# Maxima split at other heads, statistics a head later, sums cleared in the next stage, values read in one piece

## The chip, the cores and the metric

The kernel runs on one core of a Trainium2 chip. Its engines are TensorE (PE; its weight loads are shown apart as PEld), VectorE (DVE), ScalarE (ACT), GpSimd (POOL) and SyncE (SP), which here only issues transfers. The metric is the time of the whole program on the device in microseconds; the median of several runs is compared.

## The reference

Two transformer layers on 8 sequences. Each sequence is 256 image tokens of width 256 with 77 text tokens behind them, 333 rows in all; a batch of the kernel is one sequence. Everything is in float32.

```python
h = tok(x)                                   # token mixing of the image part: AFT with a local window, then a layer norm
h = concatenate([h, txt], axis=1)            # 8 x 333 x 256
h = h + attn0(layernorm(h))                  # 16 heads of 16; q, k, v, o are "holo" linears: w = amp * cos(phase)
h = h + ffn0(layernorm(h))                   # 64 experts, top 6, capacity 128 rows, and a shared expert
h = h + attn1(layernorm(h))                  # causal; q and k have a rotary part: gelu(concat([q_c, rope(q_r)]))
h = h + ffn1(layernorm(h))                   # 8 experts, top 2, and a shared expert

# each attention
s = einsum('bhqd,bhkd->bhqk', q, k) * 16 ** -0.5
out = einsum('bhqk,bhkd->bhqd', softmax(s), v)
# values of the second one
v = (gelu(x @ wkv + bkv) @ wv + bv)
```

## The kernel before, in words

The program is a row of stages with a barrier between them; within a stage each engine has its own program, in an order written out by hand, and waits on semaphores for the others. The stages and where they lie in the profiled execution:

1. The token stage (0 to about 142 us) makes the image part of `h`. POOL finishes each of the 8 images; SP stores its rows into `h` and after each writes an eighth of the experts' buffer `disp0` with empty rows. At its end SP waits for the last image's rows to be placed and then calls `clear_sums`, five transfers that write zeros into the sums and behind the output. POOL, behind its last image, sets the three rows of ones in `kst`. It also makes constants at the stage's start. VectorE computes the angles (`trig`) of the holo weights near its start.
2. `holo_qkv` (to about 242 us) makes q, k and v of layer 0. q and k are cut into three bf16 parts each (`Splitter`) and SP stores these to the array `split`.
3. The attention of layer 0, `attention_beside` with the side class `OutputRouteShare0` (242 to about 723 us).
4. The experts of layer 0 (about 759 to 985 us).
5. `rotary_qkv` (about 988 to 1124 us), with q and k in two rotations (w = 0 and 1), each of two products into `p_r`.
6. The causal attention of layer 1, the same function with `OutputRouteShare1` (1127 to about 1695 us), then the experts of layer 1 to the end.

**The attention.** `batch(it)` is a pipeline over the 8 sequences: it runs 16 heads, and for each head the scores of sequence `it` (TensorE, `a_ps`) with their row maxima (VectorE, `a_nmax`), the shifted scores and exponentials and the product with the values of sequence `it - 1`, and beside them a slice of the side work (output projection, routing, shared expert) of sequence `it - 2` or `it - 3`. The scores have one buffer of three tiles; TensorE may write a tile of the next head once VectorE has taken the maximum of it. A steady batch of layer 0 lasts about 52 us, one of layer 1 about 66 us.

The maxima go into the shifted scores as additional rows of the stack `qst`. For that they are cut into three bf16 parts and turned (`cut_maxima`), and SP brings them through memory: four stores to `rowmax`, a wait, one load back into `qst`. SP does this for half 0 (heads 0 to 7) and half 1 (heads 8 to 15) of a batch, and behind each half it issues the 12 loads of that half of the stacks `qst` and `kst` of the next sequence, once the shifted scores that read the old ones are made. The stack ring holds the sequences in use.

The side work comes in slices. The function `beside` gives head h of batch `it` slice h - 4 of sequence `it - 2` and slice h + 12 of sequence `it - 3`. In both side classes slice `SUM` adds the projection to `h` (VectorE) and takes the statistics of its rows; POOL makes the scale from them; slice `NORM` writes the normalized rows (VectorE), which TensorE turns. `SUM` falls on head 7, and the normalized rows are written at head 9 or 10.

**The rotary stage.** The values of a sequence are three tiles in `p_v`, which has two slots in one bank: TensorE makes tiles 0 and 1, VectorE adds the bias and writes them to `v`, then TensorE makes tile 2 in the first slot. VectorE takes them behind the residues of q and k.

Lines of before that matter: 108 to 111 the clears, 207 the prefill, 447 the ones, 863 the scores, 876 the shifted scores, 953 the exponentials, 997 the maxima, 1006 to 1014 the cut, 784 and 789 its stores and load, 696 the stack loads, 1287 and 1616 the sum of the side work in layer 0 and 1, 1291 and 1297 (1620 and 1626) its statistics, 1306 (1635) its normalized rows, 1197 (1532) their turning, 2015 the values' product and 2082 their addition, 2002 the rotations' products.

## Time and profile before

| | before |
|---|---|
| median of 3 runs | 2111.22 us (2107.78 to 2119.34) |
| profiled execution | 2118.45 us, span of the core 2116.6 us |
| mean granted clock of TensorE | 0.851 |
| TensorE products, weight loads | 83%, 59% of the span |
| VectorE, ScalarE, GpSimd | 45%, 28%, 27% |
| DMA engines, mean | 38.5% and 7.5% for the two kinds of queue |

The span runs from the first to the last instruction; the profiled execution's own time is 1.85 us more. A share of busy time is an average over stages with different limits. The granted clock is the speed at which TensorE may run, as a part of its full 2.4 GHz; half of it is 1.2 GHz.

### The profile page before, as it was taken

The page shows a single profiled execution, that of the slowest core. Times are in us where ns is not written, and L with a number is a line of the kernel's source. Part 1 is how long each engine was busy: PE and PEld are TensorE (multiplying, and loading weights), DVE is VectorE, ACT ScalarE, POOL GpSimd, SP SyncE. Part 2 cuts the span into 40 slices and gives each one's busy share as a digit, 9 for nine tenths or more (in the row PEclk, how much of TensorE's full clock was granted, in tenths as well). Part 3 has the DMA queues.
Part 4 walks back from the last instruction along what each step waited for, and adds up shares of the span by engine and source line. Part 5 has one row for each costly group of instructions (what it writes and reads, how often), then busy time and mean ns, then how long its engine had stood idle before and what let it go on. Part 6 is the DMA issues. An engine that isn't in the chain of part 4 may idle for free. (4 is left out here: it accounts for less than half of the span.)

```text
span 2116.6 us, 37255 instructions
## 1 busy us (share of the span) xinstructions
PE 1762.2 (83%) x10211; PEld 1248.5 (59%) x10212; DVE 957.0 (45%) x2867; ACT 601.7 (28%) x1426; POOL 579.7 (27%) x512
## 2 busy tenths in 40 slices
PE   8938789999997369994784988889889768999997
PEld 6724345555553258882441565656656557888886
DVE  5625567777763213332765766565663301111111
ACT  1113154444453012221330433333334111111111
POOL 2332101445455544442321010111011301222122
PEclk9955579889897679996885688898889889999999
DMA  4347634544410069994683333313210176555554
GB/s 105 135 156 135 122 40 52 65 45 54 43 16 9 9 173 270 272 264 97 114 147 80 38 43 43 60 42 57 38 22 22 30 252 207 173 173 160 163 174 107
DMA packets 207365, 222.75 MB, mean 105 GB/s; under 512 B 58513, under 2 KB 181795, under 8 KB 198718
## 3 DMA queue, kind: packets, MB, share of 16 engines
q1 hardware_dynamic: 157230, 199.35, 38.5%
q0 software_dynamic: 50064, 22.52, 7.5%
q8 instruction: 36, 0.59, 0.1%
q14 instruction: 35, 0.29, 0.0%
HBM read 159.61 MB, written 78.57 MB: 113 GB/s over the span
## 5 line engine op out<-in xcount | busy, mean ns | idle before, releaser
L953 ACT ACTIVATE a_probs<-a_pt 111x333 f32<-111x333 f32 (+2 forms) x768 | 280.8, 402 | 390.6 <-PE a_pt L880 218.3
L997 DVE TENSOR_REDUCE a_nmax<-a_ps 111x1 f32<-111x333 f32 (+2 forms) x768 | 292.8, 439 | 76.6 <-PE a_ps L863 66.9
L863 PE MATMUL a_ps<-kst,qst 96*111 (+3 forms) x768 | 219.7, 364 | 65.3 <-DVE a_nmax L997 41.2
L1146 POOL DMA_INDIRECT disp<-a_r_row_now,a_r_slots x144 | 195.6, 1358 | 207.2 <-issue 158.3
L876 PE MATMUL a_pt<-qst,kst 99*111 (+3 forms) x768 | 225.0, 338 | 24.0 <-ACT a_probs L953 15.2
L876 PEld LDWEIGHTS a_pt<-qst,kst 99*111 (+1 forms) x768 | 109.6, 146 | 170.0 <-issue 98.3
L2191 PE MATMUL e_ph<-e_xT,e_w 128*128 128x128 f32 x1568 | 188.5, 279 | 16.8 <-DMA e_w<-in_ew 16.1
L2191 PEld LDWEIGHTS e_ph<-e_xT,e_w 128*128 128x128 f32 x1568 | 182.1, 194 | 30.3 <-issue 24.9
L863 PEld LDWEIGHTS a_ps<-kst,qst 96*111 (+1 forms) x768 | 108.8, 149 | 136.8 <-DVE a_nmax L997 46.1
L2203 PE MATMUL e_py<-e_w2s,e_g 128*128 x784 | 181.0, 385 | 0.0
L2305 POOL DMA_INDIRECT out<-e_y,e_who x49 | 75.8, 1547 | 340.8 <-DVE e_y L2281 337.6
L2267 DVE COPY e_who<-e_x 128x1 uint32<-128x1 uint32 x49 | 7.5, 154 | 333.4 <-DMA out<-e_y,e_who 311.0
L2203 PEld LDWEIGHTS e_py<-e_w2s,e_g 128*128 128x128 f32 x784 | 146.3, 191 | 20.0
L2248 ACT ACTIVATE e_g<-e_ph 128x512 f32<-128x512 f32 x98 | 58.5, 597 | 305.8 <-PE e_ph L2191 305.8
L896 PE MATMUL a_po<-a_probs,a_values 111*32 111x333 f32 (+2 forms) x1536 | 144.6, 452 | 0.0
L1476 POOL DMA_INDIRECT disp<-a_r_row_now,a_r_slots x48 | 66.5, 1386 | 259.7 <-issue 259.7
L1916 POOL DMA_INDIRECT sum<-e_y,e_who x64 | 98.6, 1540 | 116.0 <-DMA sum<-e_y,e_who 90.4
L1801 PE MATMUL e_ph<-e_xT,e_w 128*88 128x128 f32 x1024 | 125.3, 276 | 0.0
L1801 PEld LDWEIGHTS e_ph<-e_xT,e_w 128*88 128x88 f32 x1024 | 116.4, 159 | 1.4 <-issue 0.3
L991 DVE TENSOR_TENSOR a_ps<-a_ps,a_after 111x333 f32<-111x333 f32 x128 | 65.4, 511 | 96.0 <-PE a_ps L863 92.9
L1506 PE MATMUL a_r_p<-a_r_xT,a_r_sw 128*128 128x333 f32 x256 | 91.2, 500 | 0.0
L1566 PE MATMUL a_r_p<-a_r_sw,a_r_g 128*111 128x256 f32 x384 | 88.7, 382 | 1.2 <-DVE a_r_g L1661 1.2
(291 smaller groups left out, 2501.2 us busy)
## 6 DMA issues: line engine op xcount, KB each, us to landing
e_w<-in_ew SPq DMA_DIRECT2D x49, 1024.0 KB, 5.6
e_w<-in_w SPq DMA_DIRECT2D x64, 352.0 KB
qst<-split SPq DMA_DIRECT2D x192, 83.2 KB
kst<-split SPq DMA_DIRECT2D x192, 83.2 KB
e_w<-in_w SPq DMA_DIRECT2D x64, 176.0 KB
disp<-empty SPq DMA_DIRECT2D x8, 1284.0 KB, 8.6
e_x<-disp SPq DMA_DIRECT2D x64, 160.5 KB, 4.7
e_w2s<-in_ew SPq DMA_DIRECT2D x8, 1024.0 KB, 7.7
```

Of the source, the lines that this page charges most:

```text
L863: nc.tensor.matmul(p_s[:, j, 512 - w:512], qst[0:KROWS, ds(n % ring, 1), h, TP * j:TP * j + TP].rearrange("p a n -> p (a n)"), kst[0:KROWS ...
L876: mm = nc.tensor.matmul(p_t[:, bank, q0:S], kst[:, ds(n % ring, 1), h, TP * i:TP * i + TP].rearrange("p a n -> p (a n)"), qst[:, ds(n % ri ...
L896: mm = nc.tensor.matmul(p_o[VW * a:VW * a + VW, first_key(i):S], values[half][:, i, h % NHALF, :], probs[h % (2 * NGROUP)][:, i, first_key ...
L953: nc.scalar.activation(probs[h % (2 * NGROUP)][:, i, q0:S], p_t[:, (NT * h + i) % n_banks, q0:S], ACT.Exp).then_inc(exp_made, 1)
L997: nc.vector.tensor_reduce(nmax[:, j, h:h + 1], p_s[:, j, 512 - w:512], AX_X, ALU.max, negate=True).then_inc(s_max, 1)
L1146: self.nc.gpsimd.indirect_dma_start(t.disp0, bass.IndirectOffsetOnAxis(ap=self.slots[:, j, k:k + 1], axis=0), self.row_now[:, j, :], None, ...
L1506: mm = self.nc.tensor.matmul(self.p[:, c % 2, 0:S], self.sw1[:, i, 128 * c:128 * c + 128], self.xT[:, i, :], start=(i == 0), stop=(i == 1))
L1566: mm = nc.tensor.matmul(self.p_three[:, j, :], self.g[:, c, TP * j:TP * j + TP], self.sw2[:, c, :], start=(c == 0), stop=(c == MC - 1))
L1801: mm = nc.tensor.matmul(p_h[w][u % 2][:, m, :], w13[u][:, c, I0 * w + IC * m:I0 * w + IC * m + IC], xT[u % 2][:, c, :], start=(c == 0), st ...
L1916: nc.gpsimd.indirect_dma_start(t.sum0[u % 2], bass.IndirectOffsetOnAxis(ap=who[u][:, 0:1], axis=0), y[u][:, :], None, bounds_check=T + PAD ...
L2191: mm = nc.tensor.matmul(p_h[m][:, k, :], w1[u][:, c, h0:h0 + 128], xT[u][:, c, :], start=(c == 0), stop=(c == 1))
L2203: mm = nc.tensor.matmul(p_y[u][:, 0:D], g[u][:, m, :], w2s[:, ds(e, 1), m, :].rearrange("p a n -> p (a n)"), start=(m == 0), stop=(m == MC ...
```

## The change

Four edits that stand in different stages.

1. **Token stage.** The last of the 8 prefills of `disp0` and the five clears are issued by SP at the start of `holo_qkv`, behind the barrier, and no longer at the end of the token stage. POOL sets the ones of `kst` behind its constants at the token stage's start.
2. **The cut of half 0's maxima** is made behind head 10 and no longer behind head 7, in both attentions. The one of half 1 stays behind head 15. SP's stores, its load back and the stack loads behind them follow.
3. **The statistics** of the side work go from slice `SUM` to the slice behind it, in both side classes.
4. **The rotary values** are made in one piece: `p_v` has four slots in two banks, TensorE makes three tiles in a row, and VectorE adds the bias to all of them in one instruction, between the residues of q and k.

```diff
@@ token stage, SP
-                sp.dma_start(block_of(t.disp0, n), empty[:, :, :]).then_inc(t.sem.prefilled, 16)
+                if n < B - 1:
+                    sp.dma_start(block_of(t.disp0, n), empty[:, :, :]).then_inc(t.sem.prefilled, 16)
             for u in range(2):
                 sp.wait_ge(placed[u], per_image * (B // 2))
             sp.wait_ge(late, 16 * len(late_loads))
-            clear_sums(sp, t)
@@ token stage, POOL
             pool.wait_ge(ids_set, 5)
+            nc.gpsimd.memset(t.kst[MAXROW:MAXROW + NPART, :, :, :], 1.0).then_inc(stack_ones, 1)
+            pool.wait_ge(stack_ones, 1)
             pool.wait_ge(middle, 16 * len(middle_loads))
...
             pool.wait_ge(biased, B)
-            nc.gpsimd.memset(t.kst[MAXROW:MAXROW + NPART, :, :, :], 1.0).then_inc(stack_ones, 1)
-            pool.wait_ge(stack_ones, 1)
@@ holo_qkv, SP
+            sp.dma_start(block_of(t.disp0, B - 1), t.empty[:, :, :]).then_inc(t.sem.prefilled, 16)
+            clear_sums(sp, t)
             t.clear_old(sp)
@@ attention_beside
+    CUT_AT = (10, NH - 1)
...
-                dve.wait_ge(s_max, NT * (1 + NH * n + NHALF * half + NHALF))
+                dve.wait_ge(s_max, NT * (2 + NH * n + CUT_AT[half]))
...
                         maxima(it, h)
-                        if h % NHALF == NHALF - 1:
-                            cut_maxima(it, h // NHALF)
+                        if h in CUT_AT:
+                            cut_maxima(it, CUT_AT.index(h))
@@ OutputRouteShare0.vector and OutputRouteShare1.vector
             nc.vector.tensor_tensor(h, h, self.p_three, ALU.add).then_inc(self.y_added, 1)
+        if k == self.SUM + 1:
             dve.wait_ge(self.y_added, m + 1)
@@ rotary_qkv
-    p_v = ps("pv", [TP, 2, D])
+    p_v = ps("pv", [TP, 4, D])
...
-                for half, tiles in enumerate(([0, 1], [2])):
-                    pe.wait_ge(v_ready, 2 * n + half)
-                    for j in tiles:
-                        mm = nc.tensor.matmul(p_v[:, j % 2, :], cT[64:128, TP * j:TP * j + TP], w_v[64:128, :], start=True, stop=True)
-                    mm.then_inc(v_made, 1)
+                pe.wait_ge(v_ready, n)
+                for j in range(NT):
+                    mm = nc.tensor.matmul(p_v[:, j, :], cT[64:128, TP * j:TP * j + TP], w_v[64:128, :], start=True, stop=True)
+                mm.then_inc(v_made, 1)
```

In the token stage SP's own sequence shows the first edit. This is SP from the last image's stores to the first store of q in `holo_qkv`, before; the branch of line 587 stands behind the barrier:

```order
L206 DMA h<-tok_image 34x256
L207 DMA disp<-empty 128x2568
L108 DMA sum<-blank 2560x1x256 [waits tok_late,tok_placed1,tok_placed0]
L109 DMA sum<-blank 104x256
L111 DMA sum<-blank 128x2x256 x2
L111 DMA out<-blank 128x2x256
L184 UNCONDITIONAL_BRANCH
L587 UNCONDITIONAL_BRANCH [waits barrier_Pool_Activation_PE_DVE_SP_release]
L2362 ISA x39
L564 DMA split<-hq_q_parts 128x6x333 [waits hq_q_part2]
```

And the same place in the changed kernel:

```order
L206 DMA h<-tok_image 34x256
L184 UNCONDITIONAL_BRANCH [waits tok_late,tok_placed1,tok_placed0]
L587 UNCONDITIONAL_BRANCH [waits barrier_Pool_Activation_PE_DVE_SP_release]
L589 DMA disp<-empty 128x2568
L108 DMA sum<-blank 2560x1x256
L109 DMA sum<-blank 104x256
L111 DMA sum<-blank 128x2x256 x2
L111 DMA out<-blank 128x2x256
L2364 ISA x39
L564 DMA split<-hq_q_parts 128x6x333 [waits hq_q_part2]
```

The prefill and the clears, all of SP's work between the last image row and the barrier, now stand behind it and ahead of the stores of q and k; the wait for the rows stands alone ahead of the branch.

The second and third edit show on VectorE in layer 0's attention, in batch 2, from behind head 7's maxima to the normalized rows (`a_r_` names are the side work's), before:

```order
L1006 CAST a_mparts<-a_nmax 111x3x8 [waits a0_max_stored,a0_s_max]
L1008 TENSOR_TENSOR a_mrest<-a_nmax,a_mparts 111x24 [waits dve_steps]
L1010 CAST a_mparts<-a_mrest 111x3x8 [waits dve_steps]
L1012 TENSOR_TENSOR a_mparts<-a_mrest,a_mparts 111x3x8 [waits dve_steps]
L1014 STREAM_TRANSPOSE a_mturned<-a_mparts 128x96 [waits dve_steps]
L1287 TENSOR_TENSOR h<-h,a_r_p 111x768 [waits r0_y_made,a0_max_cut]
L1291 BN_STATS a_r_stats<-h 111x6 [waits r0_y_added]
L1291 BN_STATS a_r_stats<-h 111x6 x2
L1297 BN_AGGR a_r_mv<-a_r_stats 111x2 [waits dve_steps,r0_rstd_ready]
L1297 BN_AGGR a_r_mv<-a_r_stats 111x2 x2
L997 TENSOR_REDUCE a_nmax<-a_ps 111x1 [waits a0_s_made] x9
L1306 TENSOR_SCALAR a_r_rows<-h,a_r_mv,a_r_rstd 111x256 [waits r0_rows_kept,r0_x_turned,r0_rstd_ready,r0_stats_ready]
```

After:

```order
L1290 TENSOR_TENSOR h<-h,a_r_p 111x768 [waits r0_y_made]
L1000 TENSOR_REDUCE a_nmax<-a_ps 111x1 [waits a0_s_made] x3
L1295 BN_STATS a_r_stats<-h 111x6 [waits r0_y_added]
L1295 BN_STATS a_r_stats<-h 111x6 x2
L1301 BN_AGGR a_r_mv<-a_r_stats 111x2 [waits dve_steps,r0_rstd_ready]
L1301 BN_AGGR a_r_mv<-a_r_stats 111x2 x2
L1000 TENSOR_REDUCE a_nmax<-a_ps 111x1 [waits a0_s_made] x6
L1009 CAST a_mparts<-a_nmax 111x3x8 [waits a0_max_stored,a0_s_max]
L1011 TENSOR_TENSOR a_mrest<-a_nmax,a_mparts 111x24 [waits dve_steps]
L1013 CAST a_mparts<-a_mrest 111x3x8 [waits dve_steps]
L1015 TENSOR_TENSOR a_mparts<-a_mrest,a_mparts 111x3x8 [waits dve_steps]
L1017 STREAM_TRANSPOSE a_mturned<-a_mparts 128x96 [waits dve_steps]
```

The row that follows here is that of the normalized rows (line 1310). Between the sum and the statistics now stand the maxima of one head, and the cut has moved from ahead of the sum to right ahead of the normalized rows, behind three heads' more maxima.

The fourth shows on VectorE in the rotary stage, from the residue of q to the third parts (the entries named ISA belong to the broadcast addition that follows them), before:

```order
L545 SCALAR_TENSOR_TENSOR p_p_q_rest<-p_qk,p_p_q_parts 128x666 [waits p1_q_part2,p1_q_part0,tok_ones_set]
L545 SCALAR_TENSOR_TENSOR p_p_k_rest<-p_qk,p_p_k_parts 128x666 [waits p1_k_part2,p1_k_part0]
L2082 ISA [waits tok_stack_ones]
L2082 TENSOR_TENSOR v<-p_pv,p_b_v 111x512
L2082 ISA [waits tok_stack_ones]
L2082 TENSOR_TENSOR v<-p_pv,p_b_v 111x256
L559 TENSOR_TENSOR p_p_q_parts<-p_p_q_rest,p_p_q_parts 128x666 [waits p1_q_part1,p1_q_rest]
L559 TENSOR_TENSOR p_p_k_parts<-p_p_k_rest,p_p_k_parts 128x666 [waits p1_k_part1,p1_k_rest]
```

After:

```order
L545 SCALAR_TENSOR_TENSOR p_p_q_rest<-p_qk,p_p_q_parts 128x666 [waits p1_q_part2,p1_q_part0,tok_ones_set]
L2083 ISA [waits tok_stack_ones]
L2083 TENSOR_TENSOR v<-p_pv,p_b_v 111x768
L545 SCALAR_TENSOR_TENSOR p_p_k_rest<-p_qk,p_p_k_parts 128x666 [waits p1_k_part2,p1_k_part0]
L559 TENSOR_TENSOR p_p_q_parts<-p_p_q_rest,p_p_q_parts 128x666 [waits p1_q_part1,p1_q_rest]
L559 TENSOR_TENSOR p_p_k_parts<-p_p_k_rest,p_p_k_parts 128x666 [waits p1_k_part1,p1_k_rest]
```

The two additions of 512 and 256 columns have become one of 768, and it stands ahead of the residue of k, where both stood behind it.

## Rows read from the trace of the kernel before

**Rows 1.** Timeline of the token stage's end: start us, length us, engine, line, operation

```profile
124.37 8.97 POOL L447 MEMSET kst<- 3x10656 bf16 x1
127.14 0.43 SPq L207 DMA_DIRECT2D disp<-empty  x1
132.65 0.63 SPq L108 DMA_DIRECT2D sum<-blank  x1
142.46 1.08 DVE L475 BATCH_NORM_STATS2 hq_stats<-h 111x6 f32<-111x256 f32 x3 [20.60 <-PEq L184]
158.76 0.37 SPq L564 DMA_DIRECT2D split<-hq_q_parts  x1
```

**Rows 2.** Timeline of layer 1's attention, heads 7 to 9; in brackets idle before, its end

```profile
1288.96 0.95 DVE L1616 TENSOR_TENSOR h<-h,a_r_p 111x768 f32 x1 [0.16 <-DVE a_mturned L1014]
1292.30 0.89 POOL L1489 TENSOR_TENSOR a_r_rstd<-a_r_var,half 111x3 f32<-111x3 f32 x1 [0.20 <-POOL a_r_var L1487]
1292.51 1.09 PE L863 MATMUL a_ps<-kst,qst 96*111 x3 [3.08 <-DVE a_nmax L997]
1295.08 1.38 DVE L1635 TENSOR_SCALAR a_r_rows<-h,a_r_mv,a_r_rstd 111x256 f32 x3
1296.52 1.37 PE L1532 MATMUL a_r_p<-ident,a_r_rows 111*128 111x111 f32 x6 [0.61 <-DVE a_r_rows L1635]
```

**Rows 3.** Window behind it: busy us of PE, PEld, DVE, ACT, POOL; clock, DMA share, GB/s

```profile
1293.00:1307.00 14.00, 12.68 (x65) 9.02 (x64) 7.02 (x20) 3.94 (x11) 0.69 (x2) 0.51 0.67 75
```

**Rows 4.** Timeline of layer 0's attention, heads 7 to 10, one steady batch

```profile
484.50 0.17 DVE L1006 CAST a_mparts<-a_nmax 111x24 bf16<-111x24 f32 x1
489.02 1.15 PE L863 MATMUL a_ps<-kst,qst 96*111 x3 [1.99 <-DVE a_nmax L997]
492.11 1.33 DVE L997 TENSOR_REDUCE a_nmax<-a_ps 111x1 f32<-111x333 f32 x3 [1.19 <-PE a_ps L863]
494.70 0.74 PE L1197 MATMUL a_r_p<-ident,a_r_rows 111*128 111x111 f32 x6
```

**Rows 5.** Timeline of one period of the rotary stage

```profile
1038.57 0.85 DVE L545 SCALAR_TENSOR_TENSOR p_p_k_rest<-p_qk,p_p_k_parts 128x666 f32<-128x666 f32 x1 [0.85 <-ACT p_p_k_parts L538]
1040.08 0.68 PE L2015 MATMUL p_pv<-p_w_v,p_cT 64*111 64x256 f32 x2 [2.47 <-DVE v L2082]
1040.32 1.80 POOL L2106 TENSOR_TENSOR h<-h,bo 111x768 f32 x1
1041.26 1.57 DVE L559 TENSOR_TENSOR p_p_q_parts<-p_p_q_rest,p_p_q_parts 128x666 bf16<-128x666 f32 x1
1042.76 0.84 DVE L559 TENSOR_TENSOR p_p_k_parts<-p_p_k_rest,p_p_k_parts 128x666 bf16<-128x666 f32 x1
```

**Rows 6.** The page's DMA issues: KB each, median us from issue to landing

```profile
out<-h SPq DMA_DIRECT2D x8, 288.0 KB, 2.5
```

**Rows 7.** Timeline of the token stage's start, VectorE

```profile
19.08 0.42 DVE L350 SCALAR_TENSOR_TENSOR tok_den<-tok_eq,tok_pnd 128x256 f32<-128x256 f32 x1 [0.57 <-PE tok_pnd L241]
```

**Rows 8.** Timeline of layer 0's attention, batch 1

```profile
289.65 3.31 SPq L784 DMA_DIRECT2D rowmax<-a_mturned  x4
304.53 3.31 SPq L784 DMA_DIRECT2D rowmax<-a_mturned  x4
305.30 0.63 PE L863 MATMUL a_ps<-kst,qst 96*111 96x333 bf16 x3 [1.92 <-DMA kst<-split]
```

**Rows 9.** Timeline of layer 1's attention, batch 1

```profile
1187.35 3.31 SPq L784 DMA_DIRECT2D rowmax<-a_mturned  x4
1203.28 0.70 PE L863 MATMUL a_ps<-kst,qst 96*111 96x111 bf16 x3
1204.85 3.28 SPq L784 DMA_DIRECT2D rowmax<-a_mturned  x4
```

**Rows 10.** Window of layer 0's attention behind stack loads, columns as in Rows 3

```profile
503.00:512.00 9.00, 8.85 (x50) 4.91 (x48) 7.83 (x25) 4.47 (x11) 2.71 (x2) 1.00 0.03 1
```

**Rows 11.** Timeline of layer 0's attention, TensorE, first scores of the next batch

```profile
512.22 0.80 PE L863 MATMUL a_ps<-kst,qst 96*111 x3
```

17 lines of the change are left out of this document (8 added, 9 removed).

## The prediction

> **What bounds the kernel now.** I read the page for the stages, then the timeline of each place that the change touches, asking of every wait who ends it. Four places matter.
>
> At the end of the token stage the engines sit behind a barrier while SP works [rows 1]. The last disp prefill is issued at 127.14 us, SP waits until 132.65 for the image rows to land, and only then issues the zeroing of the sums. VectorE's first work of the next stage starts at 142.46, and the first store that the next stage asks of SP is at 158.76. So 9.81 us of the span are SP's issue of the clears and the barrier. POOL's memset of the ones (8.97 us from 124.37) ends at 133.34, just after SP's wait.
>
> In the attention of layer 1, batches 2 to 7, VectorE does three things at head 7 one after the other: the cut of the maxima, the sum and the statistics. TensorE waits 3.08 us for the maxima of head 8 and another 0.61 us for the normalized rows before it turns them at 1296.52 [rows 2]. In the 14 us behind that the granted clock is 0.51, the lower level of 1.2 GHz, while TensorE is busy 12.68 us of them [rows 3]. I find this pattern, an idle stretch of about 3 us and then some 14 us at half clock, six times.
>
> In layer 0 the same wait is 1.99 us and the rows are turned at 494.70 [rows 4]. It appears in three of the six batches; in the other three TensorE is at half clock already when head 7 comes, so slow itself that VectorE keeps up.
>
> In the rotary stage TensorE stands 2.47 us between the second and the third tile of the values, because VectorE takes both residues first; the second of them waits 0.85 us for ScalarE's second part of k. VectorE then reads the third tile of the values and starts the third parts at 1041.26 [rows 5], and goes on with hardly a gap to the next rotation. The period is about 15 us and VectorE's chain sets it, so what TensorE gains there counts only as far as that chain gets shorter.
>
> **Token stage.** The clears and the last prefill move behind the barrier. SP no longer issues for 9.81 us less the barrier, which the block needs anyway: VectorE starts 9.3 us earlier. The wait of 127.14 to 132.65 has the prefill (128 x 2568 words, 1.3 MB) running beside it; without that the image rows may land earlier. The lower bound is nothing. The upper one is a landing 2.5 us after the issue, the shortest of a transfer of that size [rows 6]: at 129.6, 3 us earlier. Half of it is 1.6. Behind the barrier SP now issues prefill and clears, some 10 to 13 us, before its first store, which came 16.3 us after the stage's start [rows 1]: hidden, with 3 us of cover; without it each further us delays stores that nobody needs for one period. The memset moves to the stage's start, where POOL was idle behind its constants. VectorE's angles run then, and had 0.57 us to spare before it waited for TensorE [rows 7]. The cost is 0 to 2 us; I take 0.5. Term: -10.4.
>
> The Trainium skill speaks against this move ("GPSIMD Engine Reference", section Specifications: GpSimd shares its SBUF interface with VectorE, and instructions with two SBUF inputs contend). The trace agrees where it can be seen: the third part of q takes 1.57 us beside POOL's addition of 1040.32 to 1042.12, that of k 0.84 us behind it [rows 5]. By the page the angles would run nearly twice as long and cost 1 to 2 us, inside the bounds above.
>
> **The cut three heads on, and what hangs on it.** SP serves one queue: maxima of half 0 out and back, then the 12 loads of the next-but-one stack for half 0. These loads now begin three heads later. In batch 1 there is no side work to fill time: between the two cuts lie 8 heads in 304.53 - 289.65 = 14.9 us, 1.86 us each, and TensorE already waits 1.92 us at 305.30 for kst [rows 8]. Three heads are 5.6 us more waiting. In layer 1 the heads are (1204.85 - 1187.35) / 8 = 2.19 us, three are 6.6 us, and TensorE's first scores at 1203.28 carry no wait [rows 9]. I find the loads landing with them, within half a microsecond, so nearly all 6.6 us appear. Bounds: 5 and 7.5 us each; I take 5.6 + 6.6. Term: +12.2.
>
> In the steady batches of layer 0 the DMA engines rest from 503 on, with the stack loads done [rows 10], and the first scores that need them are at 512.22 [rows 11]: 9 us of room, less what passes between the last byte and the release. Three heads here, counted from the cut at 484.50, are 7 to 8 us. The room is just used up: 0 to 1 us in each of five batches; I take 0.2 each. Term: +1. In layer 1 a half batch lasts above 30 us and there is room.
>
> **The sum and the statistics apart, layer 1.** At head 7 VectorE now does only the sum (0.95 us); maxima of head 8 follow at once. The statistics come behind them, and since the cut no longer stands ahead, POOL's scale, which needs them, stays ready at 1293.2 as now; the normalization waits for nothing else, so it runs 1293.2 to 1294.6 in place of 1295.08 to 1296.46 and the turning starts at 1294.6 [rows 2]. The stall of 3.7 us becomes three smaller ones, 2 us together. The cut at head 10 falls in the stretch in which VectorE is busy 7.02 of 14 us [rows 3]. Gain 1.9 us in each of six batches: -11.4, bounds 1 and 3.
>
> What the clock gives back is open: 12.68 us of TensorE work at 0.51 [rows 3] would save 6.3 us at most and nothing if the clock falls all the same. Since about 2 us of idle remain, and 1.99 us sufficed in layer 0 for a fall, I take 1 us per batch: -6.
>
> **Layer 0.** The wait of 1.99 us goes, but the cut (five small instructions, the first 0.17 us; 1.3 us with their gaps) now stands at head 10 right before the normalization, and TensorE turns those rows at once. VectorE has the same work ahead of the turning in either order, and loses of it only the 1.19 us that it waited for scores [rows 4]; less some 0.3 us of new gaps that is -0.85 in three batches. Where TensorE was the bound the cut delays it by about half its length, 0.7 us, in three. Term: -0.5, bounds -5 and +4.
>
> **Rotary values in one piece.** TensorE computes three tiles in a row, and VectorE adds them once after the first residue. The one read, about 1.0 us, goes into the 0.85 us that VectorE stood before the residue of k, and pushes that to 1038.7; the third parts can start behind it at some 1040.0 instead of 1041.26 [rows 5]: -1.26 in seven periods, -1.7 in the last. That is -10.5 if all else stands. But TensorE's idle time now lies elsewhere in the period, ahead of the rotation products, for which VectorE waits. If a stretch at half clock as in [rows 3] falls on these, each microsecond of their work costs another; 1.8 us would turn the gain to +0.5 in each of eight periods. I take half the gain: -5, bounds -10.5 and +4.
>
> **Sum.** -10.4 + 12.2 + 1 - 11.4 - 6 - 0.5 - 5 = -20.1 us. The profiled execution took 2118.45 us (span 2116.6), so 2098; the runs' median is 2111.22, 7 us less, and the forecast for it is 2091 us, -0.95%.
>
> **Rivals.**
> (a) The clock stays high in layer 1. For it: much of the idle goes and it is broken up; against: 2 us remain. Six times 3 to 5 us more: about 2070. The Trainium skill leans this way ("TensorE: Matmul & The Clock Gate", Part 1: "the default state is throttled, and activity releases the throttle"). The trace agrees that the fall comes behind an idle stretch [rows 2, 3].
> (b) The gains are eaten by waits that move: in layer 0 the turning waits for cut and normalization, in rotary the second product runs at half clock. Then layer 0 gives +4, rotary +2, the clock nothing: -20.1 + 4.5 + 7 + 6 = -3, about 2108, no measurable change.
> (c) Slower: the stack loads for half 0 come late in every steady batch of layer 0, not only in batch 1. With the room of [rows 10, 11] misjudged by 4 to 5 us, five batches cost 20 to 25 us: about 2112 to 2116. It decides from 4 us per batch. Against it: the DMA engines rest from 503 on.
> (d) The clears, issued next to the stage's first stores, hold these back by 5 us or more and return half of the token gain: about 2097.
>
> **Chances.** Forecast, including (d) and sizes around it: 0.55. (a) 0.15. (b) 0.18. (c) 0.12. The range for eight in ten reaches from (a) to (b) and the lower end of (c): 2068 to 2112. About 0.5% (10.6 us) is what a measurement of this kernel can tell from no change. Faster by more: all of (a), most of the forecast: 0.63. Within: (b), the forecast's edge and most of (c): 0.29. Slower by more: 0.08.
>
> **What the profile after would show.** VectorE's first statistics near 131 us instead of 142.46. In batch 1 of both attentions a wait of about 7 us for kst before the first scores of batch 2. In layer 1 no wait of 3 us at head 8; instead waits below 1 us and one of about 1.1 us before the turning. In layer 0 a wait there too. In rotary no wait for v, and a period shorter by about 1 us. The forecast is wrong if the granted clock in either attention is very different from before, or if TensorE waits for kst in every batch.

## The result, and the profile after

| | before | changed |
|---|---|---|
| median of 12 runs | 2119.6 us (2107.78 to 2126.5) | 2127.56 us (2116.04 to 2137.92) |
| profiled execution, span | 2116.6 us | 2130.7 us |
| mean granted clock | 0.851 | 0.853 |
| TensorE, VectorE busy | 1762.2, 957.0 us | 1765.5, 970.6 us |

The changed kernel is slower by half a per cent: the ratio of the means is 1.0054, 95% interval 1.0034 to 1.0073. The forecast was 2091 us, 0.95% below the 2111.22 us that the first three runs of before had as their median.

The stages of the profiled executions, measured between the first starts of their work, say where. An attention is counted here from the last statistics or values of the stage before it to the first rows of the experts behind it, so the lines add up to the span.

| stage, us | before | changed | difference | forecast |
|---|---|---|---|---|
| token stage, up to the first statistics of `holo_qkv` | 142.5 | 141.8 | -0.7 | -10.4 |
| `holo_qkv`, first to last statistics | 71.6 | 71.6 | 0 | 0 |
| attention of layer 0 | 545.2 | 561.3 | +16.1 | +6.1 |
| experts of layer 0, load of the rotary stage | 246.4 | 246.2 | -0.2 | 0 |
| rotary stage, first to last values | 106.4 | 114.9 | +8.5 | -5 |
| attention of layer 1 | 596.7 | 583.6 | -13.1 | -10.8 |
| experts of layer 1 | 407.9 | 411.3 | +3.4 | 0 |

With the same code the stages vary from one execution to the next. In eight profiles whose token stage is that of before it ended between 138.5 and 148.4 us; in eight whose layer 0 attention is that of before this took 534.6 to 546.8 us; the experts of layer 1 took 401 to 412 us throughout. In eight whose layer 1 attention is that of before this took 592.0 to 596.7 us. So the last line means nothing, and a stage is judged by groups of profiles.

**The token stage.** The timeline of the changed kernel at its start, VectorE and then POOL (start us, length us, engine, line, operation), answers to [rows 1, 7]:

```profile
15.73 6.18 DVE L320 TENSOR_SCALAR trig<-phase 128x256 f32<-128x256 f32 x1 [5.23 <-DMA above<-in_above]
21.94 0.62 DVE L323 TENSOR_SCALAR trig<-trig 128x256 f32<-128x256 f32 x2
```

```profile
12.79 8.97 POOL L427 MEMSET kst<- 3x10656 bf16 x1
47.70 0.23 POOL L435 TENSOR_SCALAR tok_var<-tok_mv 128x2 f32<-128x2 f32 x1 [25.94 <-issue]
```

The memset runs to 21.76 us, and the first instruction of the angles, which asks for 0.29 us elsewhere, lasts until 21.91. The scale of the first image starts on POOL at 47.70, 8.2 us later than before:

```profile
39.54 0.23 POOL L433 TENSOR_SCALAR tok_var<-tok_mv 128x2 f32<-128x2 f32 x1 [26.82 <-issue]
```

So the stage loses more than the 6 us of the one instruction; the rest comes behind it, where TensorE waits 4.79 us for `tok_ekv` at 30.83 (0.16 at 25.04 before). The end of the stage, SP and VectorE:

```profile
132.94 2.75 SPq L206 DMA_DIRECT2D h<-tok_image  x4
141.61 0.33 SPq L589 DMA_DIRECT2D disp<-empty  x1
...
158.06 0.37 SPq L564 DMA_DIRECT2D split<-hq_q_parts  x1
```

```profile
141.76 1.08 DVE L475 BATCH_NORM_STATS2 hq_stats<-h 111x6 f32<-111x256 f32 x3 [11.31 <-PEq L184]
```

The last image's rows are issued 8.6 us later than in [rows 1] (124.34 there). From the end of their issue SP needs 5.9 us until it is past the barrier. In [rows 1], with the prefill beside them, 5.6 us pass until the rows have landed and the first clear is issued, so at most a few tenths were gained there. The first store of q is 16.3 us behind the first statistics, as before.

**Layer 0, a steady batch** (TensorE and VectorE), to be read beside [rows 4]:

```profile
501.95 0.79 PE L1200 MATMUL a_r_p<-ident,a_r_rows 111*128 111x111 f32 x6 [1.96 <-DVE a_r_rows L1310]
```

```profile
492.64 0.94 DVE L1290 TENSOR_TENSOR h<-h,a_r_p 111x768 f32 x1
493.54 1.33 DVE L1000 TENSOR_REDUCE a_nmax<-a_ps 111x1 f32<-111x333 f32 x3
494.79 1.07 DVE L1295 BATCH_NORM_STATS2 a_r_stats<-h 111x6 f32 x3
...
498.96 0.49 DVE L1009 CAST a_mparts<-a_nmax 111x24 bf16<-111x24 f32 x1
...
500.44 1.45 DVE L1310 TENSOR_SCALAR a_r_rows<-h,a_r_mv,a_r_rstd 111x256 f32 x3
```

The wait for head 8's maxima is gone; one of 1.31 to 1.96 us ahead of the turning stands in each of the six batches, right behind cut and rows. Two batches by window (busy us of PE, PEld, DVE, ACT, POOL; clock, DMA share, GB/s): the first is typical, the second the only one of the five at full clock.

```profile
396.03:450.53 54.50, 51.70 (x289) 28.84 (x290) 38.26 (x114) 25.30 (x60) 25.22 (x22) 0.91 0.45 48
450.53:501.95 51.42, 47.13 (x290) 25.97 (x290) 38.92 (x114) 25.30 (x60) 27.95 (x24) 1.00 0.49 50
```

In batch 1 the loads are late as forecast, 7.01 us where [rows 8] had 1.92:

```profile
311.17 1.08 PE L866 MATMUL a_ps<-kst,qst 96*111 96x333 bf16 x3 [7.01 <-DMA kst<-split]
```

**Rotary stage**, one period of TensorE and VectorE, beside [rows 5]:

```profile
1071.54 1.54 PE L2019 MATMUL p_pv<-p_w_v,p_cT 64*111 64x256 f32 x6
1074.24 2.41 PE L2007 MATMUL p_pr<-p_p_xT,p_w_rope 128*128 128x333 f32 x8
1082.47 4.69 PE L2007 MATMUL p_pr<-p_p_xT,p_w_rope 128*128 128x333 f32 x8 [5.07 <-DVEq L2078]
```

```profile
1076.43 2.37 DVE L559 TENSOR_TENSOR p_p_k_parts<-p_p_k_rest,p_p_k_parts 128x666 bf16<-128x666 f32 x1 [0.71 <-POOL p_p_k_parts L553]
1081.32 0.57 DVE L2073 SCALAR_TENSOR_TENSOR p_turned<-p_pr,p_biases,p_trig 128x333 f32<-128x333 f32 x1
1087.20 0.57 DVE L2073 SCALAR_TENSOR_TENSOR p_turned<-p_pr,p_biases,p_trig 128x333 f32<-128x333 f32 x1 [3.09 <-PE p_pr L2007]
```

The 2.47 us in the middle of the values are gone. TensorE runs on through the first rotation's products, waits 5.07 us, and makes the second's in 4.69 us at a granted clock of 0.53 (the first took 2.41 at 1.00). VectorE waits 3.09 us for them. A period takes 16.8 to 17.1 us, all but the last.

**Layer 1**, beside [rows 2, 3]:

```profile
1314.57 1.05 PE L866 MATMUL a_ps<-kst,qst 96*111 x3 [0.61 <-DVE a_nmax L1000]
1316.58 1.37 PE L1536 MATMUL a_r_p<-ident,a_r_rows 111*128 111x111 f32 x6 [0.97 <-DVE a_r_rows L1640]
```

The 3.08 us have become 0.61, and a batch takes 63.4 us instead of 66; the clock over a batch is 0.90 to 0.93 where it was 0.88 to 0.90.

### The profile page after: what moved, and what is told of

It is laid out like the page before. It is cut to its first block and busy times, and to the rows that moved or that the text cites. A ratio compares the mean times of both kernels' runs of the same rounds, so it can differ in the third digit from the quotient of the medians.

```text
span 2130.7 us, 37227 instructions
## 1 busy us (share of the span) xinstructions
PE 1765.5 (83%) x10211; PEld 1248.8 (59%) x10212; DVE 970.6 (46%) x2859; ACT 601.2 (28%) x1426; POOL 581.1 (27%) x512
## 5 line engine op out<-in xcount | busy, mean ns | idle before, releaser
L866 PE MATMUL a_ps<-kst,qst 96*111 (+3 forms) x768 | 214.4, 355 | 56.9 <-POOL a_values L826 21.1
L2193 PE MATMUL e_ph<-e_xT,e_w 128*128 128x128 f32 x1568 | 189.8, 280 | 18.6 <-DMA e_w<-in_ew 17.1
```

The costliest lines, as they stand in the source:

```text
L866: nc.tensor.matmul(p_s[:, j, 512 - w:512], qst[0:KROWS, ds(n % ring, 1), h, TP * j:TP * j + TP].rearrange("p a n -> p (a n)"), kst[0:KROWS ...
L2193: mm = nc.tensor.matmul(p_h[m][:, k, :], w1[u][:, c, h0:h0 + 128], xT[u][:, c, :], start=(c == 0), stop=(c == 1))
```

## Experiments

All ratios are to the kernel before, with 95% intervals. The lines quoted are those of each kernel, and the code is shortened where `...` stands. First each edit by itself, then what stands behind it.

### The token stage

`clears_only` has SP's part of the first edit:

```diff
+                if n < B - 1:
                     sp.dma_start(block_of(t.disp0, n), empty[:, :, :])...
-            clear_sums(sp, t)        # token stage
...
+            sp.dma_start(block_of(t.disp0, B - 1), t.empty[:, :, :])...    # holo_qkv
+            clear_sums(sp, t)
```

> Only SP's part of the first edit: the last prefill and the clears stand behind the barrier, the ones of kst stay at the token stage's end. Theory A (the memset of the ones, moved to the stage's start, is what took the gain): here the first image is finished at 39.9 us as in before, and VectorE's first statistics of holo_qkv come at 133 to 134 us instead of 142.46, bounded by the image rows' landing at 132.6 and the memset's end at 133.3; the whole is 8 to 9 us faster, a ratio of 0.996. Rival B (moving the clears gains nothing, because they then stand in the way of the next stage's stores or loads): the statistics come near 133 but holo_qkv grows by as much, and the whole is unchanged.

Measured: 0.9959 (0.9936 to 0.9983), and `holo_qkv` begins at 136.1 us. The clears do no harm where they are now: that stage keeps its 71.6 us.

`token_only` adds the memset at the start, that is the whole first edit.

> The whole first edit alone (clears behind the barrier and the memset of the ones at the token stage's start). Theory A: the first angle instruction of VectorE again takes some 6 us where it took 0.29, the first image is about 8 us late, the statistics of holo_qkv start at 141 to 142 us, and the whole is within 2 us of before. Rival B: if the late first image had another cause than the memset (loads, the clock), it is back at 39.9 us and the whole is 8 us faster.

Measured: 0.9985 (0.9963 to 1.0008). The first angle instruction took 6.87 us from 15.08, and the next stage began at 141.0 us. The memset takes back most of what the clears give.

`ones_behind_angles` has the whole first edit and lets POOL wait for the angles:

```diff
+            pool.wait_ge(trig_ready, 1)
             nc.gpsimd.memset(t.kst[MAXROW:MAXROW + NPART, :, :, :], 1.0)...
```

> The first edit with one wait more: POOL sets the ones only when VectorE's angles are done (about 18 us), so that the memset of 9 us lies beside VectorE's two casts, the gates and reciprocals of the first image. Theory A1 (the memset holds up whatever VectorE does): VectorE stands until about 27 us, the first image is 7 to 9 us late again and nothing is won. Theory A2 (it holds up only some kinds of instruction, such as the scalar operation of the angles and perhaps the casts and the reciprocal): the kinds that it holds show as instructions of several us beside it, and those that it does not keep their length; if the casts are free the first image is late by less than 1 us and the whole is 8 us faster.

Measured: 0.9943 (0.9919 to 0.9967); the next stage begins at 133.5 us, 9.0 us earlier than before and 8.3 us earlier than in the changed kernel. POOL, then VectorE beside it:

```profile
18.56 9.17 POOL L428 MEMSET kst<- 3x10656 bf16 x1 [5.84 <-DVE trig L332]
```

```profile
18.60 0.22 DVE L334 CAST identb<-ident 128x128 bf16<-128x128 f32 x1
19.39 0.42 DVE L350 SCALAR_TENSOR_TENSOR tok_den<-tok_eq,tok_pnd 128x256 f32<-128x256 f32 x1 [0.57 <-PE tok_pnd L241]
19.85 1.75 DVE L354 RECIPROCAL tok_den<-tok_den 128x256 f32<-128x256 f32 x1
21.64 0.42 DVE L359 TENSOR_TENSOR tok_y<-tok_den,tok_pnd 128x256 f32<-128x256 f32 x1
```

The reciprocal and the operations that read PSUM keep their lengths under the memset: theory A2. The cast stood at its head and kept its 0.22 us, and the memset took 9.17 us instead of 8.97.

`ones_in_pieces` keeps the early place and makes eight memsets of it:

```diff
-            nc.gpsimd.memset(t.kst[MAXROW:MAXROW + NPART, :, :, :], 1.0)...
+            for n in range(8):
+                pool.wait_ge(stack_ones, n)
+                nc.gpsimd.memset(t.kst[MAXROW:MAXROW + NPART, n // 4, 4 * (n % 4):4 * (n % 4) + 4, :], 1.0).then_inc(stack_ones, 1)
```

> The first edit with the memset at the token stage's start cut into 8 of some 1.1 us. Theory N (an instruction of VectorE of the held kind waits for the one POOL instruction that runs, and gets its turn between two): no angle instruction takes above 1.4 us, VectorE loses 1 to 4 us in all and the first image is 1 to 4 us late; the whole is 5 to 8 us faster than before. Rival O (POOL keeps hold through its row of memsets): the first angle instruction again lasts until the last piece is done, near 22 us, and the gain is gone.

Measured: 0.9977 (0.9958 to 0.9995), the next stage at 136.7 us. POOL, then VectorE:

```profile
12.79 10.17 POOL L429 MEMSET kst<- 3x1332 bf16 x8
```

```profile
16.18 0.49 DVE L320 TENSOR_SCALAR trig<-phase 128x256 f32<-128x256 f32 x1 [5.07 <-DMA above<-in_above]
16.70 2.56 DVE L323 TENSOR_SCALAR trig<-trig 128x256 f32<-128x256 f32 x2
19.29 0.42 DVE L327 SCALAR_TENSOR_TENSOR trig<-trig,phase 128x256 f32<-128x256 f32 x1
...
20.67 1.14 DVE L330 TENSOR_SCALAR trig<-trig 128x256 f32<-128x256 f32 x1
21.85 1.26 DVE L332 TENSOR_SCALAR trig<-trig 128x256 f32<-128x256 f32 x1
```

Theory N: every scalar operation waits for the piece that runs (0.49 to 1.28 us each instead of 0.29), and gets its turn before the next. The operation with two inputs in SBUF (0.42 us) is not held. The loss was larger than theory N had it: the first image's scale starts at 45.22 us, 5.7 us late and not 1 to 4, and the whole gains 5 us, the least that was expected.

### The rotary stage

`values_only` is the fourth edit alone:

```diff
-                for half, tiles in enumerate(([0, 1], [2])):
-                    <wait, addition of these tiles>
+                <wait, addition of all three>        # and the same on TensorE, with p_v in two banks
```

> Only the fourth edit, the rotary values in one piece. Theory G (TensorE no longer waits in the middle of the values, runs ahead, and then waits some 5 us for the first rotation to be read; the second rotation's products fall on the half clock, and VectorE waits for them): a period of 17.0 us where before had 14.7 and 16.6 in turns, VectorE's wait before the second rotation 3.1 us instead of 0.9, the rotary stage 8 to 9 us longer, the whole 0.4% slower. Rival H (the loss in the rotary stage of the changed kernel comes from the state in which the other edits leave it, such as late transfers of sums): here the stage is as long as in before or shorter.

Measured: 1.0025 (1.0004 to 1.0045); the stage takes 114.3 us, with TensorE's 5.07 and VectorE's 3.07 us in a period. That is theory G, and the other edits are not needed for it.

`values_behind_both` puts the one addition behind both residues:

```diff
-                cut[0].residue(...); <addition>; cut[1].residue(...)
+                cut[0].residue(...); cut[1].residue(...); <addition>
```

> The fourth edit, but with VectorE's one addition of the values behind both residues, where the two stood before. Theory G: the place on VectorE doesn't matter, TensorE still runs ahead and waits 5 to 6 us ahead of the second rotation, and the stage is again 8 us or more longer than before. Rival I (the addition ahead of the residue of k delays k's parts, POOL's part of them and so the third part, which the chain of VectorE waits for): with the old place the stage is at least 5 us shorter than with the new one.

Measured: 1.0052 (1.0029 to 1.0074), the stage 114.7 us. The place on VectorE makes no difference to the stage; the intervals of the two ratios overlap.

`sums_behind_rotation` is before with one move:

```diff
-                if more:
-                    add_sums(n + 1)
                 for w in range(2):
                     if w and more:
+                        add_sums(n + 1)
                         xf.normalize(dve, n + 1)
```

> Before, with one thing moved in the rotary stage: VectorE adds the sums and takes the statistics of the next sequence (0.94 + 1.08 + 0.31 us with gaps, 2.6 us) behind the first rotation and no longer ahead of it. Theory G says that the first rotation's read is what releases TensorE for the second rotation's products, for which VectorE waits: taken 2.6 us earlier, the period falls by 1 to 2.5 us, the stage by 8 to 20 us. Rival J (the period is VectorE's busy time plus POOL's scale of the rows, which now nothing hides): the wait for POOL, about 1.5 us, comes ahead of the normalized rows, and the stage keeps its length within 3 us.

Measured: 1.0134 (1.0106 to 1.0163), the stage 127.0 us. My theory fell here, and further than its rival said. TensorE:

```profile
1065.59 0.79 PE L510 MATMUL p_p_pxt<-ident,p_p_xn 111*128 111x111 f32 x6 [2.88 <-DVE p_p_xn L499]
1070.37 1.19 PE L2015 MATMUL p_pv<-p_w_v,p_cT 64*111 64x256 f32 x2 [2.01 <-DVE v L2081]
```

VectorE waits 1.49 us for POOL ahead of the normalized rows, as rival J said, but the stage did not keep its length. The rows come later, and TensorE, which turns them ahead of the values, waits 2.88 us in each period with the values queued behind. Releasing one product earlier was paid for twice over by another.

### The attentions

`cut_only` is the second edit and `stats_only` the third, each alone:

```diff
+    CUT_AT = (10, NH - 1)                    # cut_only
```

```diff
             nc.vector.tensor_tensor(h, h, self.p_three, ALU.add)...
+        if k == self.SUM + 1:                # stats_only, both side classes
             dve.wait_ge(self.y_added, m + 1)
```

> Only the second edit: the cut of half 0 at head 10, sum and statistics together at head 7. Theory C (the late stack loads cost their heads once in each attention, and in layer 0 the turning waits for cut and normalization in every steady batch): waits for kst of about 7 and 5 us in batch 1 where before had 1.9 and 0, TensorE's wait for the turned rows 1.3 to 2 us in every steady batch of layer 0, layer 0's attention 10 to 15 us longer, layer 1's shorter by 0 to 5 us because the cut is gone from head 7. In all 5 to 12 us slower. Rival D (in layer 0 it is the statistics a head later that cost, not the cut): layer 0 is only 5 us longer, all of it in batch 1.

Measured: 1.0102 (1.0067 to 1.0137). Layer 0 took 565.4 us, 20 more than before and not the 10 to 15 of theory C, layer 1 593.2. The waits for kst in batch 1 of layer 0 and before the turning:

```profile
313.83 1.08 PE L864 MATMUL a_ps<-kst,qst 96*111 96x333 bf16 x3 [6.82 <-DMA kst<-split]
...
512.81 0.79 PE L1198 MATMUL a_r_p<-ident,a_r_rows 111*128 111x111 f32 x6 [1.98 <-DVE a_r_rows L1307]
```

```profile
512.81:569.74 56.93, 54.00 (x290) 30.20 (x290) 38.81 (x114) 25.29 (x60) 28.69 (x25) 0.82 0.43 45
```

> Only the third edit: cut and sum stay at head 7, the statistics come a head later. Theory E (in layer 1 TensorE stood for three pieces of VectorE's work at head 7, and any of them taken away shortens the wait): TensorE's wait at head 8 falls from 3.1 to about 1.5 us, the granted clock in the 14 us behind it is higher than 0.51 in some batches, layer 1's attention is 10 to 15 us shorter, layer 0's 0 to 5 us shorter; a ratio of 0.990 to 0.995. Rival F (the gain that the changed kernel shows in layer 1, 2 to 3 us a batch, is the cut's, which moved away from the sum): the wait at head 8 stays above 2 us, the clock still falls and the gain is below 5 us.

Measured: 0.9904 (0.9874 to 0.9934), the largest gain of the four. Layer 1 took 588.8 us with waits of 1.4 us at head 8, which is what theory E said, but its clock stayed at 0.87 to 0.89: 8 us less than the profile of before, some 6 less than the median of the eight profiles that have that attention unchanged. Layer 0 took 526.9 us, 18 less than before, which no theory had:

```profile
490.62:541.59 50.97, 48.08 (x289) 26.12 (x289) 38.78 (x114) 25.25 (x60) 26.59 (x23) 1.00 0.49 50
1277.09:1342.74 65.65, 59.91 (x377) 40.78 (x377) 39.66 (x130) 22.05 (x64) 10.40 (x10) 0.89 0.31 49
```

```profile
490.62 0.79 PE L1197 MATMUL a_r_p<-ident,a_r_rows 111*128 111x111 f32 x6 [0.32 <-DVE a_r_rows L1307]
```

No wait of TensorE in the steady batches at heads 8 to 10 reaches 0.5 us, and the clock is 0.97 to 1.00 in five of them. So the third edit's gain is gone once the second stands beside it: in layer 0 the statistics alone give 18 us, the cut alone loses 20, and the two together lose 16 where their sum would be 2. The four ratios alone multiply to 1.0015, but their intervals are too wide to tell that from 1.0054; the interaction is seen in the profiles of layer 0. Two kernels made from the changed one ask whether the place beside the rows or the late loads do it.

```diff
                         maxima(it, h)
-                        if h in CUT_AT:
-                            cut_maxima(it, CUT_AT.index(h))
                     beside(side.vector, dve, it, h, third, fourth)
+                    if first and h in CUT_AT:
+                        cut_maxima(it, CUT_AT.index(h))
```

> The changed kernel with one order turned on VectorE: at head 10 the side work's normalized rows come first and the cut behind them. Theory K (in layer 0 the cut right ahead of the normalized rows makes TensorE wait 1.3 to 2 us to turn them in every steady batch, and the clock falls behind it): the wait before the turning falls below 0.7 us, the granted clock of the steady batches goes from 0.91 to near 1.00, a batch of layer 0 takes 51 to 52 us instead of 54.6, and the kernel is 12 to 20 us faster than the changed one, that is 0.990 to 0.998 of before. Rival L (it is the later loads and maxima, not the place beside the rows): layer 0 stays within 4 us of the changed kernel.

Measured: 1.0017 (0.9994 to 1.004); layer 0 took 556.4 us. The wait before the turning fell to 0 to 0.67 us, as theory K said, but waits of 0.46 to 1.51 us came at the head behind it, for the outputs of the attention (`a_att`, `a_probs`), and the steady batches took 50.9 to 58.6 us. Neither theory in full.

```diff
-                    if first:
-                        rows_of_maxima(it, half)
                     if more:
                         load_again(it + 1, half)
+                    if first:
+                        rows_of_maxima(it, half)
```

> The changed kernel with SP's order turned in each half: the 12 stack loads of the next sequence first, then the stores and the load of the maxima. Rival L (late loads cost the time in layer 0): the waits for kst in batch 1 of both attentions (7.0 and 5.2 us) go, and the steady batches shorten too, 15 us in all or more. Theory K: only the two waits of batch 1 and one of 0.9 us go, 10 to 13 us, and the steady batches of layer 0 keep 54 to 55 us with a wait of 1.3 to 2 us before the turning.

Measured: 1.0021 (1.0002 to 1.0041). Both waits for kst are gone, the steady batches of layer 0 keep 54.6 to 57.9 us with waits of 1.4 to 2.5 us before the turning. So the late loads do not make the steady batches long. Layer 0 as a whole took 559.5 us, only 1.8 less than in the changed kernel though 5 us of waiting went, and layer 1 580.3, 3.3 less.

Then the cut at other heads, with the statistics a head later:

```diff
+    CUT_AT = (8, NH - 1)                     # stats_cut_8; (9, NH - 1) in stats_cut_9
```

> Before with the statistics a head later and the cut of half 0 at head 8, one head later than before and two ahead of the normalized rows. Theory K: the cut does no harm in steady batches, these stay near 51 us in layer 0 and 65 in layer 1; only batch 1 pays one head of late loads, 1.9 and 2.2 us, so 3 to 5 us slower than with the statistics alone: a ratio to before of 0.991 to 0.993. Rival L: each batch of layer 0 grows by a third of what the cut at head 10 adds, about 1 us, and the whole by 8 to 12 us against the statistics alone.

Measured: 1.0019 (1.0003 to 1.0036), layer 0 553.1 us. Theory K, by which only the place right beside the rows does harm, fell. Layer 1 was unharmed at 588.4. In layer 0 TensorE waited 1.1 to 1.6 us for the maxima behind cut and statistics in four of the six batches.

> Before with the statistics a head later and the cut at head 9: the sum at head 7, the statistics at 8, the cut at 9, the normalized rows at 10, each alone between two heads' maxima, the largest piece 1.65 us. Theory M (what counts is the largest piece of VectorE's other work between two heads' maxima: 2.2 us with the cut at 7, 2.95 us at 8, 2.35 us and more at 10): TensorE has no wait above 0.5 us at heads 8 to 10 in layer 0, the granted clock of the steady batches is near 1.00 and each takes 51 to 52 us; only batch 1 pays two heads of late loads, 4 us in each layer; a ratio of 0.992 to 0.995. Rival L (the cost grows with the distance of the cut): layer 0's attention is 10 us or more longer than before, and the ratio 1.002 or above.

Measured: 1.0025 (1.0006 to 1.0044), layer 0 556.8 us. Theory M fell, and the length is what rival L said: no piece is larger than 1.65 us, and the clock falls all the same, here from 441 us on, behind the two small waits of the first fence.

```profile
439.40 1.15 PE L864 MATMUL a_ps<-kst,qst 96*111 x3 [0.40 <-DVE a_nmax L998]
441.09 1.19 PE L1198 MATMUL a_r_p<-ident,a_r_rows 111*128 111x111 f32 x5 [0.54 <-DVE a_r_rows L1308]
```

```profile
441.09:497.70 56.61, 55.10 (x289) 31.14 (x290) 38.56 (x115) 25.25 (x60) 28.36 (x24) 0.80 0.44 46
```

That left either the distance of the cut or the stretch from sum to rows, in which all three places lie. `cut_12_layer_0` has the three parts (below), the loads ahead of the maxima, and:

```diff
+    CUT_AT = (10 if causal else 12, NH - 1)
```

> The three parts, stack loads ahead of the maxima, cut of half 0 at head 10 in layer 1 and at head 12 in layer 0. Theory P (a cut does harm where VectorE's work from the sum to the normalized rows is still being worked off, heads 8 to 10, by making TensorE wait for maxima or rows so that the granted clock falls; at head 12, behind which VectorE stood idle 1.4 us, it does none): no wait of TensorE above 0.7 us at heads 8 to 13, the steady batches of layer 0 at 51 to 52 us with a clock near 1.00, its attention 525 to 535 us as with the cut at head 7, the ratio 0.978 to 0.984. Rival L (the cost grows with the distance of the cut): layer 0's attention is 555 us or longer, as with the cut at 8, 9 and 10 (553 to 561), and the ratio is 0.990 or more.

Measured: 0.9878 (0.9846 to 0.9911), layer 0 538.4 us. The first row is a steady batch; the second is the one that differs.

```profile
488.40:538.47 50.07, 47.90 (x292) 26.42 (x290) 38.31 (x113) 25.36 (x60) 24.83 (x22) 0.99 0.44 48
434.44:488.40 53.96, 52.40 (x289) 29.15 (x290) 38.41 (x115) 25.36 (x60) 28.80 (x24) 0.85 0.47 48
```

```profile
301.87 0.81 PE L880 MATMUL a_pt<-qst,kst 99*111 99x333 bf16 x2 [3.33 <-DMA qst<-rowmax]
...
434.44 1.15 PE L1201 MATMUL a_r_p<-ident,a_r_rows 111*128 111x111 f32 x6 [2.66 <-DVE a_r_rows L1311]
```

Neither forecast was met: 538.4 us and 0.9878 lie above what theory P gave and below what rival L gave. The steady batches decide between them. Four of the five take 49.1 to 52.3 us at a clock of 0.99 to 1.00 (50.1 to 51.0 in `stats_only`), although the cut is later than in every kernel that lost, and the five together take 255.8 us. In the two kernels below that have the same layer 0 with the cut at 7 (`three_parts_loads_first`, `three_parts_cut_10_layer_1`) they take 257.7 and 260.6. So in a steady batch the distance is not what costs. It has a price of its own in the first two sequences, waits of 3.7 and 3.3 us for the maxima's way through memory. The wait of 2.66 us in one batch came from POOL, whose scatter of an earlier sequence stood ahead of the rows' scale. It is not the late cut's: each of the four kernels with the loads first has one of 1.2 to 2.7 us at this place, also with the cut at 7, and three of the four have the slowest of their steady batches right behind it. The ratio is 0.7% worse than that of `three_parts_cut_10_layer_1`, from which this kernel differs in the cut of layer 0 alone; the two waits are half of that, and the rest is not explained.

### The parts that gain, together

`three_parts` is before with `ones_behind_angles` and the statistics a head later.

> The parts that gained, together: the clears behind the barrier with the ones set behind the angles, and the statistics a head later; the cut of half 0 at head 7 and the rotary values as before. If the parts are independent, as they stand in different stages, their ratios multiply: 0.9943 x 0.9904 = 0.985, some 32 us faster than before, 2080 to 2083 us. If the clock's stretches, which follow from where the stages start, decide a part of it, the sum can be off by up to 8 us either way.

Measured: 0.9884 (0.9855 to 0.9914), somewhat less of a gain than the product, 0.985, which lies just outside the interval. Its layer 0 took 536.9 us, with one batch at 0.88.

The next has SP's order of `changed_loads_first` as well:

> The three parts that gained, and SP issues the stack loads of a half ahead of that half's maxima in both attentions. The wait for kst in batch 1 of layer 0 (1.3 to 1.9 us) goes; nothing else is expected, since no steady batch waits for loads: 1 to 3 us faster than without, a ratio of 0.986 to 0.988. If the maxima's load now comes late, TensorE's first shifted scores of a batch wait for it, and the batches grow.

Measured: 0.9865 (0.9847 to 0.9884); the intervals of the two overlap. No wait for kst is left in batch 1 and none for the maxima came; one of 1.41 us ahead of the turning, at 423.28 us, is new, with a batch of 53.6 us behind it.

The last has, besides all that, a late cut in layer 1 alone:

```diff
+    CUT_AT = (10 if causal else 7, NH - 1)
```

> The same, with the cut of half 0 at head 10 in layer 1 alone, at head 7 in layer 0. Theory M: in layer 1 the pile at head 7 falls from 2.2 to 0.95 us and the cut at head 10 stands beside nothing, so TensorE's wait at head 8 falls from 1.4 to 0.6 us and a batch from 65.0 to 63.3 us; the stack loads no longer wait behind the maxima, so batch 1 pays nothing. Layer 1's attention is 8 to 10 us shorter than with the three parts, the whole a ratio of 0.982 to 0.985.

Measured: 0.981 (0.9791 to 0.9829), 2079.13 us in the median against 2117.16 of before beside it. It beats both kernels and is the fastest tried. A batch of layer 1 takes 63.1 to 64.4 us, and the wait at head 8 is 0.61 us in the steady batches instead of 1.4. Layer 1's attention took 586.3 us in its profile, only 2.5 to 3.5 less than in the two kernels before it and not 8 to 10, so that stage doesn't account for the ratio; the profiled execution, 2094.4 us, was the longest of the five, so where the rest of the gain lies is not shown.

## Why the prediction was wrong

**Token stage** (-10.4, measured -0.7 between two profiles; in groups about -3: 144 us in the median of the eight profiles with the old stage, 141.0 to 141.8 in the four with the new). The clears were sized nearly rightly, 9.0 us: 133.5 us with the memset out of the way (`ones_behind_angles`), 136.1 in `clears_only`, no cost behind the barrier. The failed step is "The cost is 0 to 2 us; I take 0.5" for the memset. The bound was worked out as if the two engines shared time, and the factor in "the angles would run nearly twice as long" came from [rows 5] (1.57 against 0.84 us) and not from the page named there. That row shows something else: the addition starts 0.86 us before POOL's ends and is 0.73 us longer than its fellow, so it stood and then ran at its own speed. They take turns by whole instructions: 6 us on the one instruction, and with what waits behind it the stage begins 8.3 us later than without (141.8 against 133.5). The Trainium skill says just this in another place than the one that I weighed ("SBUF — State Buffer", section Who interferes with whom): scalar operations, copies and casts that take both port pairs hold or are held for a whole instruction, while two SBUF inputs meet only a GpSimd instruction that reads, and one input outside those modes meets none. The trace agrees in each case: 6.18 us for the scalar operation, 0.42 for the one with two inputs beside a memset, 1.75 for the reciprocal. By that rule an estimate of the hold would have come out as the overlap of memset and angles, 21.76 - 15.73 = 6 us. A smaller miss: the landing of the last rows did not get 1.6 us shorter without the prefill, a few tenths at most.

**Late loads in batch 1** (+12.2). Right in mechanism and near in size: 7.01 - 1.92 = 5.1 us in layer 0 and 5.21 us in layer 1, 10.3 in all. `changed_loads_first` removes both waits, though its two attentions together are shorter by 5.1 us and not by 10. Rival (c), late loads in each batch, is out: of the steady batches of layer 0 one waits for kst, 0.86 us, near the 1 us of the sum.

**Layer 1** (-17.4 without the loads). The step on sum and statistics held: no wait of 3 us, 0.61 us at head 8 and 0.97 before the turning. With the loads taken out, 13.1 + 5.2 = 18.3 us were gained. Of that the statistics alone give 8 (`stats_only`); the cut alone gives 596.7 - 593.2 = 3.5 net of its late loads, 6.65 us in that kernel, so some 10. The profile of before is the longest of its group here, so each of these can be 2 us too large. The clock gave little: 0.90 to 0.93 over a batch. The total is near the forecast; how it divides into idle time and clock is not told apart.

**Layer 0** ("Term: -0.5, bounds -5 and +4"; measured +16.1, of which the loads' wait is 5.1, so about +11). This step failed most. The five steady batches are 5.3 us longer together, the sixth 4.1, and 6.4 us lie ahead of them, the late loads among them. With these waits gone, in `changed_loads_first`, the layer was still 14.3 us longer than before. The wait before the turning was foreseen, and its length was of the right order, 1.3 to 2 us. The error is in what stands behind it: I priced waits by their own length, and left out that the granted clock falls to half in this layer behind very little. In `stats_only`, with no wait above 0.54 us, four steady batches run at 1.00 and take 50.1 to 51.0 us. In the kernels with the cut at 8, 9 or 10 twenty-two of thirty steady batches take 54 to 59 us at a clock of 0.80 to 0.91. Not all do: in the changed kernel one that began with a wait of 1.31 us stayed at 1.00 and took 51.4.

But waits of that size are not needed for a fall. In the steady batches of the kernel before it fell three times, at 375, 430 and 536 us, with no wait of TensorE longer than 0.34 us in the 9 us ahead. The first of them, with its longest wait; the windows are the stretch ahead of the fall and the one behind it:

```profile
368.48 0.34 PE L876 MATMUL a_pt<-qst,kst 99*111 x1 [0.34 <-ACT a_probs L953]
```

```profile
366.00:375.20 9.20, 8.58 (x51) 4.20 (x50) 4.32 (x11) 4.66 (x12) 7.78 (x7) 1.00 0.53 114
375.20:388.80 13.60, 13.51 (x56) 6.33 (x56) 10.45 (x30) 5.96 (x15) 10.30 (x10) 0.50 0.28 54
```

That the kernel before already lost 2 us a batch to half clock ([rows 4] and this stretch) was in the trace, and I counted only the wait, and only in three batches; `stats_only` shows what lay there, 18 us. Which places do harm is shown by the length of the stage: 553 to 561 us with the cut at 8, 9 and 10 beside the late statistics, 527 to 538 with it at 7 and 12. That VectorE is still working off the sum, the statistics and the cut when it comes to the rows is a reading that fits all five, but it is argued and not shown. What brings the clock down stays open: the small waits of the cut at 9 are followed by a fall, as much idle time in `stats_only` is not, and in the kernel before it fell behind shorter ones.

**Rotary** (-5, measured +8.5). "I take half the gain" failed in sign, outside the bound of +4. What the text named as a danger happened in every period but the last: the idle time gathered in one wait of 5 us ahead of the products for which VectorE waits, and these ran at half clock, 4.69 us where they took 2.51 before. Before, the half clock behind the 2.47 us fell on the first rotation's products, 2.5 to 4.1 us long, and VectorE, still busy with the parts, waited for them 1.4 us at most outside the first and the last period. The third part of k also ran beside POOL's addition, 2.37 us where 0.84 is its length alone, the same turn-taking as in [rows 5].

Rival (b) named both places, at 4 and 2 us; they cost 11 and 8.5, and together with the memset's 8.3 they outweigh layer 1. The measured time lies above the whole range of 2068 to 2112 us. Part of that is the start of the sum: 2111.22 us was the median of three runs, and that of twelve is 2119.6.

## What to carry to other kernels

Look at what stands behind a wait, not only at its length: in layer 0 here most batches with a later cut, whose waits were 0.4 to 2.5 us, took 3 to 8 us more than those that kept the full clock, and a move that gathers several short waits into a long one ahead of a product on the chain loses even though less time is waited elsewhere. A GpSimd instruction moved into an idle place has to be laid against the kinds of VectorE instruction that run there, with its overlap as the least price. Two edits that each clear the same stretch can undo each other: time each alone before sizing the pair.

## What the runs showed of the hardware

The memset on 3 partitions held a scalar operation on 128 partitions of float32 for 6.18 and 6.87 us, to within 0.2 us of its end, and eight memsets of 1332 columns let one such operation in between each two. The other way round, a cast of 0.22 us at its head made the memset 9.17 us instead of 8.97. A VectorE addition of two SBUF inputs (128x666) beside GpSimd's addition of 111x768 took 2.37 us instead of 0.84. The granted clock fell to 1.2 GHz behind a stretch in which TensorE's waits were no longer than 0.40 and 0.54 us, and in the kernel before behind one whose longest wait was 0.34 us.
